# One-hots of a count block made two blocks ahead, half of them on GpSimd, with 128-column stationaries, in a graph layer kernel

## The chip, the cores and the metric

The kernel runs on one NeuronCore of one Trainium2 chip. The metric is the device time of one execution in microseconds (us), lower being better. A NeuronCore has TensorE (PE in the rows; its weight loads are PEld), VectorE (DVE), ScalarE (ACT), GpSimd (POOL) and SyncE (SP, which only issues DMAs here).

## What is computed

A graph transformer layer over 625 nodes of 512 features, cut to what matters:

```python
xn  = layernorm(x)                                   # [625, 512]
gnn = relu(xn @ W_self[node_type] + b_self[node_type]
           + segment_sum(xn[src] @ W_rel[edge_type] + b_rel[edge_type], dst))   # 10625 edges, 3 types
mix = linear_attention(xn, Wqkv, temperature) @ Wproj.T + bproj                 # 8 heads of 64
x   = x + gnn + mix
out = x + switch_ffn(layernorm(x))                   # 16 experts, capacity 46
```

## The kernel before

The 625 nodes are five tiles (`NT`) of 125 rows (`T`). Transposed activations lie in `xhi`/`xlo` with 128 columns for each tile, of which 125 are filled. Matrices are split into two fp16 parts, so a product of one tile by one matrix (`split_product`, L668) is 12 matmuls of 512 columns: tasks `("mm", m, t)` for k, v, q and the relation matrices r0 to r2, and `("self", t, r)` for the self matrices. The attention output `("y", t)` has the same size. `("turn", m, kc)` transposes a quarter of a matrix with four matmuls, after which ScalarE makes its high part and VectorE its low part; `("direct", m, h)` does this without a transpose. Products go round three PSUM banks (`mr`), transposes round three others (`tr`), and a bank is reused when its last reader is done.

**Edges.** The sum over edges is a product with a count matrix A[source and type, destination], held in `at_sb`. A is built in 20 blocks ("windows", `("win", w)`) of 32 destinations. For one window the edges sorted by destination are fetched from a scratch tensor in HBM to `wkeys`, as 5 groups of 128 edges. VectorE turns each group into two one-hots (`onehots`, L1068): a row one-hot `onehot_l` [128 x 125] (L1071) and a code one-hot `onehot_h` [128 x 480] (L1072), both by comparing `iota_s` with a number per partition. TensorE multiplies and adds the five pairs (`window`, L679, matmul L682) into one of two banks `abank`, and ScalarE copies the bank to `at_sb` (L944). Both one-hots have two buffers. Before that VectorE computes tiles, rows, windows, keys and counts from the edge list (`edge_tiles`, `edge_keys`, `edge_counts`, L1015 to L1053: six pieces `("edge", i)`), a `("count",)` matmul adds the counts over partitions, `edge_limits` makes the offsets (`s_lim`), and GpSimd fetches the keys of each window with one DMA (L606). Afterwards `("agg", t, part)` multiplies A by the relation products `xr` (L814); the experts follow.

**Order.** The list `TASKS` (L221 to L279), written by hand, sets the order on TensorE, ScalarE and VectorE alike: each engine walks it and does its own share of each task in that order. VectorE's share of a product is its low part or its add (L1134, L1098, L1161), that of `("den", t)` is the attention denominator (L1152 to L1157), that of `("win", w)` is the ten one-hot instructions. GpSimd has its own program: constants, DMAs of small inputs, four adds for the keys' sum (L576), five adds of `bproj` (L583), the scratch and window DMAs, and then small DMAs of bias rows (L613 to L618) that the first `agg` waits for (`s_brows`).

Of the kernel before, what the change touches and what calls it, by code (L numbers as in the profile page):

```python
# [5 lines left out]
def gps_layer_kernel(  # L6
# [78 lines left out]
    with ctx:  # L85
# [3 lines left out]
        def sem(name):  # L89
            return ctx.enter_context(nc.semaphore(name))  # L90
# [54 lines left out]
        onehot_l = sb("onehot_l", [P, 2, J, P], F16)  # L145
# [64 lines left out]
        def expert(e):  # L210
# [11 lines left out]
        TASKS += [("mm", "k", 0), ("x", 2), ("mm", "k", 1), ("x", 3), V[0], ("mm", "k", 2), ("x", 4), V[1],  # L222
                  ("mm", "k", 3), V[2], V[3], EDGE[0], ("mm", "k", 4), EDGE[1]]
# [5 lines left out]
        TASKS += [("mm", "r0", 0), *R1, ("mm", "r0", 1), DEN[0], ("mm", "r0", 2), DEN[1], ("mm", "r0", 3), DEN[2],  # L229
                  ("mm", "r0", 4), DEN[3], ("mm", "r1", 0), DEN[4], ("mm", "r1", 1), QT[0], R2[0], WINS[3],  # L230
                  ("mm", "r1", 2), QT[1], QT[2], WINS[4], ("mm", "r1", 3), QT[3], R2[1], WINS[5], ("mm", "r1", 4),
                  WINS[6]]
        TASKS += [("ot", g) for g in range(HP)] + [QT[4], ("mm", "r2", 0), WINS[7], ("ot", HP)]
        TASKS += weave(tiles("y"), S[0:4] + WINS[8:10])
        TASKS += [("mm", "r2", 1), S[4], ("order",), ("sw",), ("mm", "r2", 2), WINS[10], E0[0], ("mm", "r2", 3),
                  S[5], WINS[11], E0[1], ("mm", "r2", 4), WINS[12], E0[2]]
        SELF = [("self", t, r) for t in range(NT) for r in range(NTY)]
        TASKS += weave(SELF, [E0[3]] + WINS[13:15] + E1[0:1] + WINS[15:17] + E1[1:2] + WINS[17:19] + E1[2:3]
                       + WINS[19:] + E1[3:4])
# [165 lines left out]
        s_oh = sem("onehots_ready")  # L405
        s_ohf = sem("onehots_free")
# [72 lines left out]
        def window_bank(b):  # L479

            return abank[b][0:T + 1, 0:HW]
# [45 lines left out]
        def _(pool):  # L527
            steps = [0]

            def link(ins):  # L530
# [6 lines left out]
                                    pattern=[[-1, P]], channel_multiplier=1).then_inc(s_const, 1)  # L537
            nc.gpsimd.memset(qnT.rearrange("p g (t c) -> p g t c", c=P)[:, :, :, T:P], 0.0).then_inc(s_const, 1)
# [32 lines left out]
            nc.gpsimd.memset(onehot_l[:, :, :, T:T + 1], 1.0).then_inc(s_const, 1)  # L571
# [84 lines left out]
        def _(pe):  # L656
# [22 lines left out]
            def window(b, o, first, final):  # L679

                for j in range(J):
                    last = nc.tensor.matmul(window_bank(b), onehot_l[:, o, j, 0:T + 1], onehot_h[:, o, j, :],  # L682
# [5 lines left out]
            for task in TASKS:  # L688
# [11 lines left out]
                elif kind == "mm":  # L700
                    m = task[1]
                    if m == "k":
                        tr.wait_emptied(pe, ("x", i))
# [10 lines left out]
                elif kind == "win":  # L714
# [7 lines left out]
                    window(i % 2, i % 2, True, True).then_inc(s_ohf, 1)  # L722
# [43 lines left out]
                elif kind == "y":  # L766
# [6 lines left out]
                    cols = slice(i * P, i * P + T)  # L773
                    for g in range(HP):
                        for n, (part, w) in enumerate(((0, hi_of("p")), (0, lo_of("p")), (1, hi_of("p")))):
                            last = nc.tensor.matmul(mr.bank(task)[0:T, :], oT[:, part, g, cols], w[:, g, :],  # L776
                                                    start=(g == 0 and n == 0), stop=(g == HP - 1 and n == 2))
                    last.then_inc(mr.filled, 1)
                elif kind == "general":

                    with pe.If(ordered < 1):
                        with pe.Fori(0, NW) as w:
                            pe.wait_ge(s_gabf, w + 1)
                            for o in range(2):
                                pe.wait_ge(s_goh, w * NG + o + 1)
                                window(0, o, o == 0, False).then_inc(s_gohf, 1)
                            with pe.Fori(1, NG // 2) as gp:
                                for o in range(2):
                                    pe.wait_ge(s_goh, w * NG + gp * 2 + o + 1)
                                    window(0, o, False, False).then_inc(s_gohf, 1)  # L790
# [10 lines left out]
                elif kind == "agg":  # L801
# [9 lines left out]
                    for n in range(i * count, (i + 1) * count):  # L811
                        held = T + 2 if n % NT == 0 else T + 1
                        for part in range(2):
                            last = nc.tensor.matmul(mr.bank(u)[0:T, :], at_sb[0:held, n, t * P:t * P + T],  # L814
# [52 lines left out]
        def _(act):  # L867
# [3 lines left out]
            for task in TASKS:  # L871
# [65 lines left out]
                elif kind == "win":  # L937
# [6 lines left out]
                    nc.scalar.activation(window_rows(i), window_bank(i % 2).rearrange("p (s r d) -> p s r d", s=NT, r=R),  # L944
                                         ACT.Copy).then_inc(s_abf, 1)
                elif kind == "general":

                    with act.If(ordered < 1):
                        act.sem_inc(s_gabf, 1)
                        with act.Fori(0, NW) as w:  # L950
                            act.wait_ge(s_gohf, (w + 1) * NG + 2)
                            nc.scalar.activation(window_rows(w),
                                                 window_bank(0).rearrange("p (s r d) -> p s r d", s=NT, r=R),
# [20 lines left out]
        def _(dve):  # L974
# [40 lines left out]
            def edge_tiles():  # L1015

                link(V.memset(cnt[:], 0.0))
                dve.wait_ge(s_edge, 5 * 16)
                link(V.tensor_copy(ef[0:EP], edges[0:EP]))
                ends = ef[0:EP, 0:2, :]  # L1020
                link(V.tensor_scalar(etile[0:EP], ends, float(T), None, ALU.is_ge))
                for t in range(2, NT):
                    link(V.scalar_tensor_tensor(out=etile[0:EP], in0=ends, scalar=float(t * T), in1=etile[0:EP],
                                                op0=ALU.is_ge, op1=ALU.add))
                link(V.scalar_tensor_tensor(out=erow[0:EP], in0=etile[0:EP], scalar=-float(T), in1=ends, op0=ALU.mult,
# [298 lines left out]
```

## Time and profile before

| | us |
|---|---|
| median of 3 runs | 443.58 (440.88 to 445.6) |
| the profiled execution | 440.72 |
| its span, first to last instruction | 438.9 |
| PE busy in the span | 323.6 (74%) |
| PEld busy | 212.3 (48%) |
| DVE busy | 230.6 (53%) |
| ACT busy | 122.3 (28%) |
| POOL busy | 76.7 (17%) |
| mean granted clock of TensorE | 0.892 of full speed |

Busy time is an average over stages with different limits. Matmuls are pipelined and their recorded durations overlap (one of 512 columns is drawn 0.38 us long and the next starts 0.215 us after it), so costs are read from the distance of starts. The time that a change is worth in a stage is read from the wait that ends last there.

### The profile page before, as it was taken

Reading aid. Unit: us, or ns where it says so; the run is one execution under the profiler, and the core shown is the slowest. Engines: PE = TensorE matmul, PEld = TensorE weight load, DVE = VectorE, ACT = ScalarE, POOL = GpSimd, SP = SyncE. Lnnn points to the kernel's source line nnn. Section 1 sums busy time; section 2 is a strip of 40 time slices with the busy share of each in tenths; the row PEclk is TensorE's granted clock in tenths of the full one; section 3 lists DMA queues with packets and bytes.
Section 4 is the critical chain, followed back from the end, with each engine's and each line's share of the span. In section 5 each row is a group of like instructions: output and inputs, shape, how many; then the busy total and the mean of one; then the engine's idle time right before and its main releaser. Section 6 shows DMA issues by size and latency. Waiting matters only on the chain.

```text
span 438.9 us, 4568 instructions
## 1 busy us (share of the span) xinstructions
PE 323.6 (74%) x1557; PEld 212.3 (48%) x1557; DVE 230.6 (53%) x598; ACT 122.3 (28%) x209; POOL 76.7 (17%) x108
## 2 busy tenths in 40 slices
PE   1699786558936486676567777779999969999590
PEld 0476464335524244334344434446777655667360
DVE  4727944235953345524433322532677976597481
ACT  1433104113213135002222101112333352556260
POOL 8216703448000000000000000000000006301521
PEclk9799989689959889769889968899999987999897
DMA  7912312113200200500112000003432344356511
GB/s 227 243 76 96 108 7 92 9 14 95 93 1 0 96 1 0 191 1 1 44 52 96 1 0 0 1 0 98 98 125 71 130 153 142 97 167 202 146 22 17
DMA packets 18873, 33.07 MB, mean 75 GB/s; under 512 B 3235, under 2 KB 3393, under 8 KB 18852
## 3 DMA queue, kind: packets, MB, share of 16 engines
q1 hardware_dynamic: 15316, 29.83, 21.0%
q0 software_dynamic: 3536, 2.97, 4.3%
q8 instruction: 13, 0.21, 0.2%
q14 instruction: 8, 0.07, 0.1%
HBM read 30.55 MB, written 3.22 MB: 77 GB/s over the span
## 4 chain that ended last, share of the span: by engine, by line
PE 51%; DVE 28%; issue 6%; DMA 5%; ACT 4%; POOL 2%; SPq 1%; POOLq 1%; DVEq 0%; ACTq 0%
PE mbank L674 20%; PE abank L682 8%; PE mbank L814 7%; PE tbank L662 6%; DVE early L1072 5%; DVE onehot_l L1071 4%; PE mbank L776 4%; PE mbank L861 2%; DMA out_dram<-early,owner 2%; DVE xr L1134 1%; PE mbank L731 1%; DVE wlo L1085 1%; PE mbank L759 1%; DVE wlo L995 1%; DMA x_sb<-in_x_dram 1%
## 5 line engine op out<-in xcount | busy, mean ns | idle before, releaser
L682 PE MATMUL abank<-early,onehot_l 128*126 128x480 f16 x100 | 34.9, 499 | 75.1 <-DVE early L1072 75.1
L674 PE MATMUL mbank<-whi,xhi 128*125 128x512 f16 x180 | 73.7, 409 | 0.7 <-DVE early L1130 0.6
L674 PE MATMUL mbank<-wlo,xhi 128*125 128x512 f16 x180 | 72.8, 404 | 0.0
L674 PE MATMUL mbank<-whi,xlo 128*125 128x512 f16 x180 | 71.5, 397 | 0.0
L662 PE MATMUL tbank<-ident,stage 128*128 128x128 f32 x320 | 51.9, 292 | 19.2 <-DMA stage<-in_L_mix_Wqkv_dram 9.8
L682 PEld LDWEIGHTS abank<-early,onehot_l 128*126 128x126 f16 x100 | 15.9, 178 | 89.1 <-issue 86.9
L662 PEld LDWEIGHTS tbank<-ident,stage 128*128 128x128 f32 x320 | 42.6, 152 | 32.1 <-issue 22.6
L944 ACT ACTIVATE at_sb<-abank 126x480 f16<-126x480 f32 x20 | 11.4, 570 | 119.8 <-PE abank L682 119.8
L630 POOL MEMSET at_sb<- 32x1024 f16 x1 | 0.9, 946 | 241.0 <-PE mbank L814 241.0
L881 ACT ACTIVATE whi<-tbank 128x512 f16<-128x512 f32 x44 | 26.2, 598 | 47.8 <-PE tbank L662 47.7
L814 PE MATMUL mbank<-xr,at_sb 126*125 126x512 f16 (+1 forms) x150 | 35.8, 380 | 0.0
L995 DVE SCALAR_TENSOR_TENSOR wlo<-tbank,whi 128x512 f16<-128x512 f32 x44 | 29.3, 685 | 12.3 <-ACT whi L881 12.1
L674 PEld LDWEIGHTS mbank<-whi,xhi 128*125 128x125 f16 x180 | 26.8, 149 | 16.3 <-issue 4.1
L995 DVE SCALAR_TENSOR_TENSOR early<-tbank,early 128x512 f16<-128x512 f32 x20 | 13.5, 688 | 40.2 <-ACT early L881 40.1
L674 PEld LDWEIGHTS mbank<-whi,xlo 128*125 128x125 f16 x180 | 26.5, 147 | 16.6 <-issue 4.0
L1072 DVE TENSOR_SCALAR early<-iota_s,wkeys 128x480 f16<-128x480 f16 x100 | 34.0, 340 | 0.0
L674 PEld LDWEIGHTS mbank<-wlo,xhi 128*125 128x125 f16 x180 | 26.7, 148 | 14.4 <-issue 3.4
L1071 DVE TENSOR_SCALAR onehot_l<-iota_s,wkeys 128x125 f16<-128x125 f16 x100 | 25.6, 256 | 3.7 <-DMA wkeys<-key_scratch 3.7
L1134 DVE SCALAR_TENSOR_TENSOR xr<-mbank,xr 125x512 f16<-125x512 f32 x15 | 10.3, 688 | 32.2 <-ACT xr L921 32.2
L1098 DVE SCALAR_TENSOR_TENSOR xs<-mbank,nmask,xs 125x512 f32<-125x512 f32 x10 | 7.5, 751 | 33.6 <-PE mbank L674 33.6
L814 PEld LDWEIGHTS mbank<-xr,at_sb 126*125 126x125 f16 (+1 forms) x150 | 19.7, 137 | 8.8
L606 POOL DMA_DIRECT2D wkeys<-key_scratch x20 | 14.2, 710 | 30.7 <-issue 30.7
(201 smaller groups left out, 457.3 us busy)
## 6 DMA issues: line engine op xcount, KB each, us to landing
stage<-in_L_ffn_expert_w_dram SPq DMA_DIRECT2D x16, 1024.0 KB, 5.3
stage<-in_L_gnn_W_rel_dram SPq DMA_DIRECT2D x3, 1024.0 KB, 5.5
stage<-in_L_gnn_W_self_dram SPq DMA_DIRECT2D x3, 1024.0 KB, 5.2
stage<-in_L_mix_Wqkv_dram SPq DMA_DIRECT2D x2, 1024.0 KB, 15.8
x_sb<-in_x_dram SPq DMA_DIRECT2D x5, 224.0 KB
out_dram<-x_sb SPq DMA_DIRECT2D x5, 224.0 KB
stage<-in_L_mix_Wqkv_dram SPq DMA_DIRECT2D x4, 256.0 KB, 5.1
stage<-in_L_mix_Wproj_dram SPq DMA_DIRECT2D x1, 1024.0 KB, 5.2
```

What stands on the lines that cost most here:

```text
L606: pool.dma_start(wkeys[:, bass.ds(w, 1), :, :].rearrange("p w k j -> p (w k) j"), key_dram[:, bass.ds(start, GE)].rearrange("k (p j) -> p ...
L662: last = nc.tensor.transpose(tr.bank(task)[:, i, 0:n], chunk, ident[0:n, 0:n])
L674: last = nc.tensor.matmul(bank, lhs, rhs[:, kc, :], start=first, stop=(kc == KC - 1 and n == 2))
L682: last = nc.tensor.matmul(window_bank(b), onehot_l[:, o, j, 0:T + 1], onehot_h[:, o, j, :], start=(first and j == 0), stop=(final and j == ...
L776: last = nc.tensor.matmul(mr.bank(task)[0:T, :], oT[:, part, g, cols], w[:, g, :], start=(g == 0 and n == 0), stop=(g == HP - 1 and n == 2))
L814: last = nc.tensor.matmul(mr.bank(u)[0:T, :], at_sb[0:held, n, t * P:t * P + T], xr[0:held, part, n, :], start=(n == 0 and part == 0), sto ...
L881: ins = nc.scalar.activation(hi_of(task[1])[:, :, i * P:(i + 1) * P], bank[:], ACT.Copy, scale=WS)
L944: nc.scalar.activation(window_rows(i), window_bank(i % 2).rearrange("p (s r d) -> p s r d", s=NT, r=R), ACT.Copy).then_inc(s_abf, 1)
L995: V.scalar_tensor_tensor(out=low, in0=tr.bank(task)[:, :, 0:low.shape[2]], scalar=scale, in1=high, op0=ALU.mult, op1=ALU.subtract).then_in ...
L1071: V.tensor_scalar(onehot_l[:, o, j, 0:T], iota_s[:, 0:T], rows[:, j], None, ALU.is_equal)
L1072: last = V.tensor_scalar(onehot_h[:, o, j, :], iota_s[:, 0:HW], float(shift), codes[:, j], ALU.add, ALU.is_equal)
L1134: V.scalar_tensor_tensor(out=xr[0:T, 1, n, :], in0=mr.bank(task)[0:T, :], scalar=RS, in1=xr[0:T, 0, n, :], op0=ALU.mult, op1=ALU.subtract)\
```

## The change

- A new kind of task `("oh", w)` makes window w's code one-hots on VectorE. The helper `wins(a, b)` puts `("oh", w + 2)` right behind `("win", w)`; windows 0 and 1 have theirs ahead, behind `DEN[3]` and `DEN[4]`. For it VectorE waits until window w-2 has left TensorE (two buffers of `onehot_h`, as before).
- The row one-hots are made by GpSimd (`row_onehots`), into four buffers of `onehot_l`. Window w's wait for window w-4 to have left TensorE. They are put between the groups of window DMAs: DMAs of groups 0 and 1, rows of group 0, DMAs of group 2, rows of group 1, DMAs of group 3, rows of groups 2 and 3, and then the bias-row DMAs.
- TensorE waits for both (`s_oh`, `s_ohl`) at a window.
- No window stands any more among the q products. The first is now behind the second r1 product; the others are spread over r1, r2, y and the first 14 self products.
- The key work is nine pieces instead of six, from the second k product on. The count matmul, the limits and the bias work stand behind `ks` and `kv`.
- Stationaries of the products, windows, y and `agg` are 128 columns wide instead of 125 or 126, and 128 rows of the bank are written. GpSimd zeroes the pad columns of `xhi`, `xlo` and `onehot_l`.

```diff
-        onehot_l = sb("onehot_l", [P, 2, J, P], F16)
+        NL = 4
+        onehot_l = sb("onehot_l", [P, NL, J, P], F16)
...
-        EDGE = [("edge", i) for i in range(6)]
-        WINS = [("win", w) for w in range(NW)]
+        EDGE = [("edge", i) for i in range(9)]
+
+        def wins(a, b):
+
+            return [task for w in range(a, b) for task in [("win", w)] + [("oh", w + 2)] * (w + 2 < NW)]
+
...
-                  ("mm", "k", 3), V[2], V[3], EDGE[0], ("mm", "k", 4), EDGE[1]]
-        TASKS += [("mm", "v", 0), Q[0], EDGE[2], ("mm", "v", 1), Q[1], EDGE[3], ("mm", "v", 2), Q[2], EDGE[4],
-                  ("mm", "v", 3), Q[3], EDGE[5], ("mm", "v", 4), ("bias",), ("count",)]
-        TASKS += [("ks",), ("kv",), ("lim",)]
-        TASKS += [("mm", "q", 0), R0[0], ("mm", "q", 1), R0[1], PT[0], ("mm", "q", 2), PT[1], WINS[0],
-                  ("mm", "q", 3), PT[2], WINS[1], ("mm", "q", 4), PT[3], WINS[2]]
+        TASKS += [("mm", "k", 0), ("x", 2), ("mm", "k", 1), ("x", 3), V[0], EDGE[0], ("mm", "k", 2), ("x", 4), V[1],
+                  EDGE[1], ("mm", "k", 3), V[2], V[3], EDGE[2], ("mm", "k", 4), EDGE[3]]
+        TASKS += [EDGE[4], ("mm", "v", 0), Q[0], EDGE[5], ("mm", "v", 1), Q[1], EDGE[6], ("mm", "v", 2), Q[2], EDGE[7],
+                  ("mm", "v", 3), Q[3], EDGE[8], ("mm", "v", 4)]
+        TASKS += [("ks",), ("kv",), ("count",), ("lim",), ("bias",)]
+        TASKS += weave(tiles("mm", "q"), R0 + PT)
...
+                  ("mm", "r0", 4), DEN[3], ("oh", 0), ("mm", "r1", 0), DEN[4], ("oh", 1), ("mm", "r1", 1), QT[0],
+                  *wins(0, 1), R2[0], ("mm", "r1", 2), QT[1], QT[2], *wins(1, 2), ("mm", "r1", 3), QT[3], *wins(2, 3),
+                  R2[1], ("mm", "r1", 4), *wins(3, 4)]
+        TASKS += [("ot", g) for g in range(HP)] + [QT[4], ("mm", "r2", 0), *wins(4, 5), ("ot", HP)]
+        TASKS += [("y", 0), S[0], S[1], ("y", 1), *wins(5, 6), ("y", 2), S[2], *wins(6, 7), ("y", 3), S[3], *wins(7, 8),
+                  ("y", 4)]
+        TASKS += [("mm", "r2", 1), *wins(8, 9), S[4], ("order",), ("sw",), ("mm", "r2", 2), *wins(9, 10), E0[0],
+                  ("mm", "r2", 3), S[5], *wins(10, 11), E0[1], ("mm", "r2", 4), *wins(11, 12), E0[2]]
         SELF = [("self", t, r) for t in range(NT) for r in range(NTY)]
+        ROUNDS = [wins(w, w + 1) for w in range(12, NW)]
+        TASKS += [SELF[0], *ROUNDS[0], E0[3], SELF[1], *ROUNDS[1], SELF[2], E1[0], SELF[3], *ROUNDS[2], SELF[4], E1[1],
+                  SELF[5], *ROUNDS[3], SELF[6], *ROUNDS[4], SELF[7], E1[2], SELF[8], *ROUNDS[5], SELF[9], E1[3],
+                  SELF[10], *ROUNDS[6], SELF[11], SELF[12], *ROUNDS[7], SELF[13], SELF[14]]
...
+            for part in (xhi, xlo):
+                nc.gpsimd.memset(part[:].rearrange("p k (t c) -> p k t c", c=P)[:, :, :, T:P], 0.0)
...
+            def row_onehots(w):
+
+                if w >= NL:
+                    pool.wait_ge(s_ohf, w - NL + 1)
+                for j in range(J):
+                    last = nc.gpsimd.tensor_scalar(onehot_l[:, w % NL, j, 0:T], iota_s[:, 0:T], wkeys[:, w, 0, j:j + 1],
+                                                   None, ALU.is_equal)
+                last.then_inc(s_ohl, 1)
+
             for g in range(NW // WGROUP):
+                if g >= 2:
+                    pool.wait_ge(s_wk[g - 2], 16 * WGROUP)
+                    for w in range((g - 2) * WGROUP, (g - 1) * WGROUP):
+                        row_onehots(w)
                 with pool.Fori(g * WGROUP, (g + 1) * WGROUP) as w:
...
+            for g in range(NW // WGROUP - 2, NW // WGROUP):
+                pool.wait_ge(s_wk[g], 16 * WGROUP)
+                for w in range(g * WGROUP, (g + 1) * WGROUP):
+                    row_onehots(w)
...
-                bank, cols, first = mr.bank(task)[0:T, :], slice(t * P, t * P + T), True
+                bank, cols, first = mr.bank(task)[:], slice(t * P, (t + 1) * P), True
...
                     pe.wait_ge(s_oh, i + 1)
-                    window(i % 2, i % 2, True, True).then_inc(s_ohf, 1)
+                    pe.wait_ge(s_ohl, i + 1)
+                    window(i % 2, i % NL, i % 2, True, True).then_inc(s_ohf, 1)
...
-            def onehots(o, shift, rows, codes):
+            def code_onehots(o, shift, codes):
 
                 for j in range(J):
-                    V.tensor_scalar(onehot_l[:, o, j, 0:T], iota_s[:, 0:T], rows[:, j], None, ALU.is_equal)
                     last = V.tensor_scalar(onehot_h[:, o, j, :], iota_s[:, 0:HW], float(shift), codes[:, j], ALU.add,
                                            ALU.is_equal)
```

## Rows read from the trace of the kernel before

**Rows 1.** Waits of PE from 60 to 304.5 us: total us, times, longest.

```profile
PE abank L682 <- DVE early L1072: 75.1, 19, 7.7
```

**Rows 2.** Stretches: length, busy of PE, PEld, DVE, ACT, POOL; PEclk, DMA share, GB/s.

```profile
33.00:60.00 27.00, 21.94 (x109) 14.59 (x108) 23.28 (x72) 5.67 (x10) 15.06 (x18) 0.95 0.33 85
60.00:304.50 244.50, 169.44 (x709) 105.34 (x709) 101.93 (x295) 50.01 (x80) 23.11 (x40) 0.87 0.13 40
304.50:349.00 44.50, 44.50 (x267) 32.67 (x266) 32.74 (x88) 15.52 (x30) 0.00 (x0) 1.00 0.31 95
349.00:438.90 89.90, 68.05 (x390) 46.30 (x388) 56.46 (x114) 40.59 (x71) 23.92 (x20) 0.89 0.41 120
```

**Rows 3.** Timeline of one window among self products: start, us, instruction, idle before.

```profile
236.70 0.75 DVE L1098 SCALAR_TENSOR_TENSOR xs<-mbank,nmask,xs 125x512 f32<-125x512 f32 x1 [1.13 <-PE mbank L674]
237.37 0.25 DVE L1071 TENSOR_SCALAR onehot_l<-iota_s,wkeys 128x125 f16<-128x125 f16 x1
...
239.19 0.34 DVE L1072 TENSOR_SCALAR early<-iota_s,wkeys 128x480 f16<-128x480 f16 x1
239.68 1.20 PE L682 MATMUL abank<-early,onehot_l 128*126 128x480 f16 x5 [3.02 <-DVE early L1072]
240.71 0.38 PE L674 MATMUL mbank<-whi,xhi 128*125 128x512 f16 x1
```

**Rows 4.** Chain of waits: a product at full and one at low clock.

```profile
27.57 2.59 PE mbank L674 x12
...
91.97 4.20 PE mbank L674 x12
```

**Rows 5.** Groups by line and shape: count, busy us, mean ns, idle before.

```profile
L1072 DVE TENSOR_SCALAR early<-iota_s,wkeys 128x480 f16<-128x480 f16 x100 | 34.0, 340 | 0.0
...
L1071 DVE TENSOR_SCALAR onehot_l<-iota_s,wkeys 128x125 f16<-128x125 f16 x100 | 25.6, 256 | 3.7 <-DMA wkeys<-key_scratch 3.7
L1085 DVE SCALAR_TENSOR_TENSOR wlo<-stage,whi 128x1024 f16<-128x1024 f32 x12 | 14.5, 1220 | 4.5 <-ACT whi L908 4.5
...
L589 POOL TENSOR_SCALAR_AFFINE_SELECT tri<-ones 128x128 f16<-128x128 f16 x1 | 0.3, 292 | 0.1
...
L583 POOL TENSOR_TENSOR x_sb<-x_sb,at_sb 125x512 f32<-125x512 f32 x5 | 6.3, 1293 | 0.3 <-POOL xs L576 0.3
```

**Rows 6.** Timeline of DVE and POOL during the key work.

```profile
36.78 1.08 DVE L1023 SCALAR_TENSOR_TENSOR at_sb<-at_sb 125x170 f32<-125x170 f32 x3
...
37.86 1.26 POOL L576 TENSOR_TENSOR xs<-xs,early 125x512 f32<-125x512 f32 x1 [2.19 <-ACT early L924]
37.90 1.42 DVE L1025 SCALAR_TENSOR_TENSOR at_sb<-at_sb 125x170 f32<-125x170 f32 x1
...
42.09 1.22 DVE L1035 SCALAR_TENSOR_TENSOR at_sb<-at_sb 125x85 f32<-125x85 f32 x1
```

**Rows 7.** Timeline of DVE and POOL at the start of the kernel.

```profile
11.72 2.14 DVE L1011 TENSOR_SCALAR sd<-sd 125x5 f32<-125x5 f32 x1
...
13.70 0.23 POOL L571 MEMSET onehot_l<- 128x10 f16 x1
```

**Rows 8.** Waits of PE from 33 to 60 us.

```profile
PE abank L748 <- DVE cnt L1053: 4.5, 1, 4.5
```

**Rows 9.** Chain of waits: VectorE's start of two denominator rounds.

```profile
108.03 0.68 DVE xr L1134
...
111.20 0.60 DVE xr L1134
```

**Rows 10.** Groups by line and shape: the window DMAs on POOL, then the bias rows.

```profile
L606 POOL DMA_DIRECT2D wkeys<-key_scratch x20 | 14.2, 710 | 30.7 <-issue 30.7
...
L613 POOL DMA_DIRECT2D xr<-brow_hi x3 | 1.7, 555 | 0.0
```

**Rows 11.** Timeline: POOL's first window DMA.

```profile
69.19 0.71 POOL L606 DMA_DIRECT2D wkeys<-key_scratch  x1 [14.87 <-issue]
```

**Rows 12.** Groups by line and shape: weight loads of 125 and of 128 columns.

```profile
L674 PEld LDWEIGHTS mbank<-whi,xhi 128*125 128x125 f16 x180 | 26.8, 149 | 16.3 <-issue 4.1 <-DVE early L1130 0.8 <-DVE xlo L995 0.5
...
L847 PEld LDWEIGHTS tbank<-early 125*128 125x128 f16 x80 | 8.2, 106 | 8.4 <-issue 4.0
```

More of the change, by code:

```diff
@@ L405, in gps_layer_kernel @@
         s_oh = sem("onehots_ready")
+        s_ohl = sem("row_onehots_ready")
         s_ohf = sem("onehots_free")
@@ L677, in split_product, with window @@
                 last.then_inc(mr.filled, 1)
-            def window(b, o, first, final):
+            def window(b, l, o, first, final):
                 for j in range(J):
-                    last = nc.tensor.matmul(window_bank(b), onehot_l[:, o, j, 0:T + 1], onehot_h[:, o, j, :],
+                    last = nc.tensor.matmul(window_bank(b), onehot_l[:, l, j, :], onehot_h[:, o, j, :],
                                             start=(first and j == 0), stop=(final and j == J - 1),
@@ L772, in _ @@
                     mr.wait_free(pe, task)
-                    cols = slice(i * P, i * P + T)
+                    cols = slice(i * P, (i + 1) * P)
                     for g in range(HP):
                         for n, (part, w) in enumerate(((0, hi_of("p")), (0, lo_of("p")), (1, hi_of("p")))):
-                            last = nc.tensor.matmul(mr.bank(task)[0:T, :], oT[:, part, g, cols], w[:, g, :],
+                            last = nc.tensor.matmul(mr.bank(task)[:], oT[:, part, g, cols], w[:, g, :],
                                                     start=(g == 0 and n == 0), stop=(g == HP - 1 and n == 2))
@@ L813, in _ @@
                         for part in range(2):
-                            last = nc.tensor.matmul(mr.bank(u)[0:T, :], at_sb[0:held, n, t * P:t * P + T],
+                            last = nc.tensor.matmul(mr.bank(u)[:], at_sb[0:held, n, t * P:(t + 1) * P],
                                                     xr[0:held, part, n, :], start=(n == 0 and part == 0),
@@ L1013, in _, with edge_tiles, edge_windows @@
                                    op1=ALU.mult).then_inc(s_norm, 1)
[L1015 to L1019, printed above, removed]
+            def edge_tiles(final):
                 ends = ef[0:EP, 0:2, :]
-                link(V.tensor_scalar(etile[0:EP], ends, float(T), None, ALU.is_ge))
-                for t in range(2, NT):
+                if not final:
+                    link(V.memset(cnt[:], 0.0))
+                    dve.wait_ge(s_edge, 5 * 16)
+                    link(V.tensor_copy(ef[0:EP], edges[0:EP]))
+                    link(V.tensor_scalar(etile[0:EP], ends, float(T), None, ALU.is_ge))
+                for t in range(3, NT) if final else range(2, 3):
                     link(V.scalar_tensor_tensor(out=etile[0:EP], in0=ends, scalar=float(t * T), in1=etile[0:EP],
                                                 op0=ALU.is_ge, op1=ALU.add))
-                link(V.scalar_tensor_tensor(out=erow[0:EP], in0=etile[0:EP], scalar=-float(T), in1=ends, op0=ALU.mult,
-                                            op1=ALU.add))
-            def edge_keys():
-                row, win, key = erow[0:EP, 1, :], ewin[0:EP, :], ekey[0:EP, :]
+                if final:
+                    link(V.scalar_tensor_tensor(out=erow[0:EP], in0=etile[0:EP], scalar=-float(T), in1=ends,
+                                                op0=ALU.mult, op1=ALU.add))
+            def edge_windows():
+                row, win = erow[0:EP, 1, :], ewin[0:EP, :]
                 link(V.tensor_scalar(win, row, float(WIN), None, ALU.is_ge))
@@ L1034, in edge_keys @@
                                                 op1=ALU.add))
-                link(V.scalar_tensor_tensor(out=key, in0=win, scalar=float(HW - WIN), in1=row, op0=ALU.mult,
-                                            op1=ALU.add))
+            def edge_keys():
+                key = ekey[0:EP, :]
+                link(V.scalar_tensor_tensor(out=key, in0=ewin[0:EP, :], scalar=float(HW - WIN), in1=erow[0:EP, 1, :],
+                                            op0=ALU.mult, op1=ALU.add))
                 for part, step in ((etile[0:EP, 1, :], HW * P // WIN), (etile[0:EP, 0, :], R * WIN),
@@ L1045, in edge_counts @@
             def edge_counts(part):
-                for w in range(part * WGROUP, min((part + 1) * WGROUP, NW - 1)):
+                for w in range(part * 4, min(part * 4 + 4, NW - 1)):
                     upto = (w + 1) * WIN // P * T + (w + 1) * WIN % P
@@ L1050, in edge_counts @@
                                          ALU.add, accum_out=cnt[0:EP, w:w + 1]))
-                if part == NW // WGROUP - 1:
+                if part == NW // 4 - 1:
                     link(V.tensor_tensor(cmp[0:EP, 0, :], ef[0:EP, 1, :], ef[0:EP, 2, :], ALU.is_gt))
@@ L1169, in _ @@
                     ordered = dve.value_load(limi[0:1, NW:NW + 1], min_val=0, max_val=1)
-                elif kind == "win":
+                elif kind == "oh":
                     if i == 0:
@@ L1189, in _ @@
                                     kg = gkeys[:, :, bass.ds(gp * 2 + o, 1), :]
-                                    onehots(o, 0, kg[:, 0].rearrange("p w j -> p j w"),
-                                            kg[:, 1].rearrange("p w j -> p j w")).then_inc(s_goh, 1)
+                                    for j in range(J):
+                                        V.tensor_scalar(onehot_l[:, o, j, 0:T], iota_s[:, 0:T], kg[:, 0, :, j], None,
+                                                        ALU.is_equal)
+                                    code_onehots(o, 0, kg[:, 1].rearrange("p w j -> p j w")).then_inc(s_goh, 1)
                             dve.wait_ge(s_goh, (w + 1) * NG)
```

37 lines of the change are left out of this document (15 added, 22 removed).

## The prediction

> **What bounds the kernel now.** I read the groups of the page first, where the window matmuls L682 have the largest idle time before any group of TensorE, then the waits of PE by stretch, the table of stretches, and one period on the timeline. From 60 to 304.5 us PE is busy 169.4 of 244.5 us [rows 2], and all of the idle 75.1 us stands before windows, in 19 waits for VectorE's last one-hot [rows 1]. The timeline shows why [rows 3]: VectorE walks the same list as TensorE, so it starts a window's one-hots only after it has emptied the product in front. VectorE takes from 236.70 to 237.37 to empty it, ten one-hots run from there to 239.5, and TensorE idles 3.02 us. There is a second price. A product takes 2.59 us at the full clock and 4.20 us where the clock is partly granted [rows 4], and the mean granted clock of this stretch is 0.87; in the next one, where PE never idles, it is 1.00 [rows 2].
>
> **How much work TensorE has there.** At full clock a product is 2.59 us, a window 1.03 us (239.68 to 240.71) [rows 3] and a turn, a third of a product's 12 matmuls at a quarter of the width in two passes, about 0.43 us. From 60 us to the first `agg` there are 40 products (103.6), 20 windows (20.6), 17 turns and the small sw (7.6), the `ot` matmuls (eight wide and eight narrow fp32 ones, about 4.3) and the rest of `kv` (4.3): 140.4 us, against 244.5 used. Of the 104 us between, 75.1 is idle. The busy 169.4 exceeds the work by 29.0; some 4 of that is the drawn tail of the last matmul before each of the 19 waits (0.38 minus 0.215 each, rounded up), so about 25 is low clock.
>
> **Part by part.**
>
> 1. *Windows two ahead.* Code one-hots of window w+2 start when window w leaves TensorE and are needed one product, one window and one product later, at least 2.59 + 1.03 + 2.59 = 6.2 us. VectorE's code one-hots step 0.25 us (from the first short one at 237.37 to the fifth long one at 239.19 are four pairs and a short one; with 0.16 for a short one, a pair is 0.42 and the long one in it 0.25 [rows 3]): 1.25 us for five. Hence no wait from window 2 on. This takes the 75.1 us away, apart from what stays at window 0.
>
> 2. *Row one-hots on GpSimd.* No row shows this operation there. Nearest by shape is the fp16 select of 128x128, 292 ns; the far bound is the two-input add of 125x512, 1293 ns, which by elements would be 0.32 us for 125 [rows 5]. I take 0.3 us: 1.5 us for a window, four windows ahead. It can't be nothing, as fills alone take 0.23 [rows 7]. But VectorE and GpSimd hinder each other here. Three VectorE instructions took 1.08 us together while GpSimd was idle; during a GpSimd add of 1.26 one of the same shape took 1.42, and the next, during other adds, 1.22 [rows 6]. Both one-hots are now released by the same event (window w done frees code buffer w+2 and row buffer w+4), so I let them alternate: 5 x (0.25 + 0.3) = 2.75 us of VectorE for each window, against 2.1 before. The shortest distance between windows is a product and a window, 3.6 us, so TensorE stays ahead only in y, where VectorE also has an L1161 (0.69) and a half matrix (1.22) [rows 5], 4.7 us against 3.6 for three windows. That backlog of about 3 us is less than the 6.2 us of lead.
>
>    The Trainium skill (SBUF — State Buffer, Who interferes with whom) states that a 2-port VectorE instruction and a GpSimd one take a shared port pair as an exclusive lock, the later one blocking fully. The trace agrees: the small VectorE operations took as long as GpSimd's add. By that rule alone moving half of the one-hots would win VectorE nothing; by the step above that doesn't matter as long as the one-hots have cover.
>
> 3. *The start of the windows.* The windows no longer stand in q, so q runs 5 products and four turns, 14.7 us, from about 55.4 + 4.3 = 59.7 (part 5) to 74.4. VectorE becomes the chain then: the r1 halves (2 x 1.22) and five denominators with an emptied product each, 3.17 us a round [rows 9], with `("oh", 0)` behind the fourth. From r0's first product at 77.0 plus two evacuations (1.3) it is 78.3 + 2.4 + 4 x 3.17 + 1.25 = 94.6, against TensorE at window 0 after 5 + 2 products and a turn, 74.4 + 18.6 = 93.0. GpSimd's first 20 row one-hots fall into this stretch and block up to 6 us of it; I take 3. So window 0 waits about 94.6 + 3 - 93.0 = 4.6 us, and low clock behind it costs about 2 (in the 4 of the sum). Window 1's one-hots (one denominator and 1.25 us later) come as TensorE reaches it.
>
> 4. *GpSimd's queue.* Rows 0 to 3 wait behind ten window DMAs, 1.5 us each ((14.2 + 30.7 - 14.9)/20) [rows 10, 11]. The first was at 69.2 and will be at about 64, so they are issued by 79 and the rows done by 86: early enough. DMAs of groups 2 and 3 now wait for windows 0 and 5; their keys are needed ten windows later. The 15 bias-row DMAs (at most 0.555 us each, 8.3) [rows 10] stood at 100 us and move behind the last row one-hots, which need window 15. After that TensorE has nine self products and four windows left, 27 us, against 1.5 + 8.3 + 2 for landing: hidden. Without that cover `agg` would be late by the difference.
>
> 5. *Key work and count.* PE idles 27.0 - 21.9 = 5.1 us from 33 to 60 [rows 2], 4.5 of it at the count matmul, which waits for VectorE's counts [rows 8], the rest because an emptied v product came late behind blocked key work. Starting earlier and counting behind `kv` removes both: 5.1 us. VectorE has the room, 23.3 of 27.0 busy there, part of it blocked time.
>
> 6. *Fills.* L1011 (2.14 us for a 5-column operation, on the chain) ends as GpSimd's run of fills ends [rows 7]. Three more fills lengthen that run by at most 3 x 0.23; I take 0.5 us, all on the path.
>
> 7. *128 columns.* A step of 0.215 us covers a weight load of 0.149, and the load of a 128-column fp16 stationary is shorter still, 0.106 [rows 12]. I cost it at nothing; if the first load of each group counted, it would gain 0.04 x 60, 2.5 us.
>
>    The Trainium skill (TensorE: Matmul & The Clock Gate, Weight-path perf modes) has 128 weights in fp16 load about twice as fast; the shorter row for the wider load agrees. Under hidden loads it gives no other time than the sum.
>
> **The sum.** From 60 - 5.1 + 0.5 = 55.4 us, 140.4 of work ends at 195.8. Add 4.6 for window 0, 1.5 where `ot` waits for banks behind window 3's successors on VectorE, and 4 of low clock that stays: 205.9 instead of 304.5, 98.6 less. The 134.4 us behind it have no windows and are left as they are [rows 2]. Span 340.3, and 1.8 around it: 342.1. The median of the runs was 2.9 over the profiled one, so 345; I add 2 for small waits at the list's new joints: **347 us**.
>
> **Rivals.**
>
> *GpSimd's one-hot is dear (A).* If it costs 1.29 us and VectorE alternates with it, each window takes VectorE 5 x (1.29 + 0.25) + 0.7 = 8.4 us. Eighteen windows behind the first two are then 151 us instead of TensorE's 97: 54 more, 401. For it speaks only that the operation is unseen and that blocking of that length was seen [rows 6]; against it the 292 ns row [rows 5]. Values between give 350 to 400.
>
> *VectorE's order keeps a stall (B).* The buffer wait sits in VectorE's queue with the next product's emptying behind it, and that with turns and halves. If each window keeps 1 us, with its clock, it is 20 us and a few more: 368. For it: VectorE would be busy about 60% of the stretch in bursts; against it: three banks.
>
> *The other side (C).* Slower than before needs GpSimd to be the bound outright: 100 row one-hots from 79 us on must outlast 304.5 us, so 2.3 us each, 1.8 times the longest add. Then 1% slower is 448, from 2.3 us on.
>
> *Nothing comes of it (D).* The wait at L682 changes its releaser to GpSimd at the old length; that needs 2.2 us each, about 443.
>
> **Chances.** Forecast 0.68 (own range 337 to 360: the low end takes lock, `ot`, and kept clock as nothing), A 0.12, B 0.15, C 0.03, D 0.02. The range 337 to 376 takes in the forecast and B and the lower part of A. One per cent either way is about what a measurement of this kernel can tell from no change: faster 0.95, same 0.02, slower 0.03.
>
> **What would show it.** Right: PE idle before L682 falls from 75 to under 10 us, nearly all at window 0; granted clock over 0.95 from 60 us to the first `agg`; first `agg` near 206; row one-hots near 0.3 us; `kv` 5 us earlier. Wrong: row one-hots over 0.6 us, code one-hots stretched well past 0.34, windows that wait for GpSimd, or a first `agg` that waits for `s_brows`.

## The result, and the profile after

The changed kernel takes 334.59 us in the median (330.35 to 335.52), against 443.87 for the kernel before on the same chip: a ratio of 0.751 [0.743, 0.760]. Predicted were 347 us and a range of 337 to 376, so it is faster as forecast, and 2.4 us below the low end. The profiled execution took 334.48, with a span of 332.9. Executions of one kernel can differ by more than 1.5%: every ratio here compares only the faster ones of both kernels, and every median takes in all.

The page's line of busy times, then its groups of the one-hots on GpSimd and VectorE, of the window matmuls and of one weight load (the last column is the idle time before the group, with its releaser):

```profile
PE 295.9 (89%) x1557; PEld 169.9 (51%) x1557; DVE 215.7 (65%) x498; ACT 122.0 (37%) x209; POOL 145.9 (44%) x211
L619 POOL TENSOR_SCALAR onehot_l<-iota_s,wkeys 128x125 f16<-128x125 f16 x100 | 68.7, 704 | 19.2 <-PE abank L711 19.0
L1108 DVE TENSOR_SCALAR early<-iota_s,wkeys 128x480 f16<-128x480 f16 x100 | 35.4, 417 | 6.5 <-PE abank L711 6.4
L711 PE MATMUL abank<-early,onehot_l 128*128 128x480 f16 x100 | 23.8, 369 | 2.4 <-issue 2.4
L703 PEld LDWEIGHTS mbank<-whi,xlo 128*128 128x128 f16 x180 | 17.8, 99 | 22.1 <-issue 1.4
```

The window matmuls (L711, before L682) have 2.4 us of idle time ahead of them where 75.1 stood [rows 1]. A row one-hot on GpSimd (L619) costs 0.70 us, and the code one-hots (L1108) went from a mean of 340 ns [rows 5] to 417. The stretches again (columns as in [rows 2]), cut at the first product of q, the first `agg` and 44.5 us behind it:

```profile
33.00:55.60 22.60, 22.59 (x131) 13.70 (x130) 13.86 (x58) 4.59 (x9) 14.34 (x17) 1.00 0.40 102
55.60:197.30 141.70, 138.54 (x675) 67.94 (x674) 95.18 (x202) 49.73 (x80) 92.09 (x140) 0.99 0.23 69
197.30:241.80 44.50, 44.50 (x267) 27.37 (x266) 32.75 (x88) 15.51 (x30) 0.00 (x0) 1.00 0.30 95
241.80:332.90 91.10, 69.44 (x390) 47.85 (x388) 56.25 (x114) 40.59 (x71) 23.91 (x20) 0.86 0.41 119
```

TensorE is busy in 138.5 of the 141.7 us up to the first `agg`, at a granted clock of 0.99. The first `agg` stands at 197.3 instead of 304.5. Behind it little has moved: 135.6 us against 134.4. All waits of PE in the second stretch:

```profile
PE abank L711 <- issue: 2.4, 1, 2.4
PE mbank L790 <- DVE early L1203: 0.8, 1, 0.8
```

The first is window 0. The trace names no releaser there, but the timeline of VectorE does: the code one-hots of window 0 end at 91.3, where TensorE starts.

```profile
89.10 0.69 DVE L1195 TENSOR_TENSOR early<-early,den 125x512 f32<-125x512 f32 x1
89.71 1.59 DVE L1108 TENSOR_SCALAR early<-iota_s,wkeys 128x480 f16<-128x480 f16 x5
```

Pieces of the chain of waits, where the start, the joint at `ks`, `kv` and the count (L779), and window 0 can be read:

```profile
17.97 3.98 PE mbank L703 x12
...
50.05 0.86 PE mbank L770 x2
50.92 4.70 PE mbank L762 x40
55.62 0.13 PE abank L779 x2
55.76 5.19 PE mbank L703 x24
...
89.02 2.39 issue
91.41 1.44 PE abank L711 x5
```

`ks` (L770) and `kv` (L762) took 0.86 + 4.70 us. Before, behind the 4.5 us wait for the counts [rows 8], the same matmuls stood in the chain like this:

```profile
57.42 1.67 PE mbank L739 x2
59.09 5.42 PE mbank L731 x40
```

### The profile page after: what moved, and what is told of

It reads as the page before. It is cut to its first block, busy times and chain, and to the rows that moved or that the text cites. A ratio compares the mean times of both kernels' runs of the same rounds, so it can differ in the third digit from the quotient of the medians.

```text
span 332.9 us, 4597 instructions
## 1 busy us (share of the span) xinstructions
PE 295.9 (89%) x1557; PEld 169.9 (51%) x1557; DVE 215.7 (65%) x498; ACT 122.0 (37%) x209; POOL 145.9 (44%) x211
## 4 chain that ended last, share of the span: by engine, by line
PE 72%; DVE 10%; DMA 6%; issue 4%; POOL 2%; ACT 2%; SPq 2%; POOLq 1%; ACTq 0%
PE mbank L703 35%; PE tbank L691 10%; PE mbank L845 9%; PE abank L711 6%; PE mbank L807 4%; PE mbank L892 3%; DMA out_dram<-early,owner 2%; PE mbank L762 1%; DMA x_sb<-in_x_dram 1%; DVE early L1108 1%; DMA out_dram<-x_sb 1%; PE abank L858 1%; POOL owner_scratch L667 1%; DVE early L1328 1%; SPq L504 1%
## 5 line engine op out<-in xcount | busy, mean ns | idle before, releaser
L619 POOL TENSOR_SCALAR onehot_l<-iota_s,wkeys 128x125 f16<-128x125 f16 x100 | 68.7, 704 | 19.2 <-PE abank L711 19.0
L703 PE MATMUL mbank<-whi,xhi 128*128 128x512 f16 x180 | 69.5, 386 | 0.1
L703 PE MATMUL mbank<-wlo,xhi 128*128 128x512 f16 x180 | 69.3, 385 | 0.0
L703 PE MATMUL mbank<-whi,xlo 128*128 128x512 f16 x180 | 69.2, 385 | 0.0
L1108 DVE TENSOR_SCALAR early<-iota_s,wkeys 128x480 f16<-128x480 f16 x100 | 35.4, 417 | 6.5 <-PE abank L711 6.4
L845 PE MATMUL mbank<-xr,at_sb 126*128 126x512 f16 (+1 forms) x150 | 35.7, 379 | 0.0
L703 PEld LDWEIGHTS mbank<-whi,xlo 128*128 128x128 f16 x180 | 17.8, 99 | 22.1 <-issue 1.4
L703 PEld LDWEIGHTS mbank<-whi,xhi 128*128 128x128 f16 x180 | 17.9, 99 | 19.6 <-issue 1.6
L703 PEld LDWEIGHTS mbank<-wlo,xhi 128*128 128x128 f16 x180 | 17.8, 99 | 19.4 <-issue 1.4
L711 PE MATMUL abank<-early,onehot_l 128*128 128x480 f16 x100 | 23.8, 369 | 2.4 <-issue 2.4
L845 PEld LDWEIGHTS mbank<-xr,at_sb 126*128 126x128 f16 (+1 forms) x150 | 14.6, 99 | 13.3
```

The lines of the kernel that those rows point to most:

```text
L619: last = nc.gpsimd.tensor_scalar(onehot_l[:, w % NL, j, 0:T], iota_s[:, 0:T], wkeys[:, w, 0, j:j + 1], None, ALU.is_equal)
L703: last = nc.tensor.matmul(bank, lhs, rhs[:, kc, :], start=first, stop=(kc == KC - 1 and n == 2))
L711: last = nc.tensor.matmul(window_bank(b), onehot_l[:, l, j, :], onehot_h[:, o, j, :], start=(first and j == 0), stop=(final and j == J - 1 ...
L845: last = nc.tensor.matmul(mr.bank(u)[:], at_sb[0:held, n, t * P:(t + 1) * P], xr[0:held, part, n, :], start=(n == 0 and part == 0), stop=( ...
L1108: last = V.tensor_scalar(onehot_h[:, o, j, :], iota_s[:, 0:HW], float(shift), codes[:, j], ALU.add, ALU.is_equal)
```

## The experiments

Theory 1 was: the windows waited because VectorE made a window's one-hots only after emptying the product in front, and making the code one-hots two windows ahead takes the wait away; GpSimd is no bound at its measured 0.70 us because it has more than five microseconds for each window; the key pieces are worth about the 4.5 us wait. The rivals gave the gain to the relief of VectorE by GpSimd, or to the new task list itself.

**What takes the stall away.** Three kernels, the first two with the changed list:

```diff
 e2_codes_in_place (row one-hots stay on GpSimd)
-            return [... for task in [("win", w)] + [("oh", w + 2)] * (w + 2 < NW)]
+            return [... for task in [("oh", w), ("win", w)]]
 e11_list_only: the same, and the row one-hots in VectorE's "oh" task
+                    for j in range(J):
+                        V.tensor_scalar(onehot_l[:, i % NL, j, 0:T], iota_s[:, 0:T], wkeys[:, i, 0, j:j + 1], None,
+                                        ALU.is_equal)
 e3_before_two_ahead: the kernel before, with this behind its list, and "oh" instead of "win" on VectorE
+        TASKS = [new for task in TASKS
+                 for new in ([("oh", 0), ("oh", 1)] if task == WINS[0] else []) + [task]
+                 + ([("oh", task[1] + 2)] if task[0] == "win" and task[1] + 2 < NW else [])]
```

> The changed kernel with each window's code one-hots made at the window itself instead of two ahead; row one-hots stay on GpSimd, all else as changed. Theory 1: every window waits again for VectorE to empty the product (0.6) and for five code one-hots (1.25 to 1.6 us), about 2.2 us, and the clock falls behind it: 20 x 2.2 = 44 us plus 10 to 20 of low clock, 385 to 400 us. Theory 2: the half taken by GpSimd already leaves VectorE short enough: under 360 us.

> The changed kernel's list, nine key pieces and 128 columns, but with both one-hots of each window made on VectorE at the window itself, as before the change: everything but the two ahead and GpSimd. Theory 1: each window costs the old 3.02 us of idle and low clock; only the start (8 us) and the better cover of the denominators (windows 0 to 2 no longer stop the q products: up to 8 us) are gained: 0.93 to 0.96 of the kernel before, 415 to 430 us. Theory 2 (the new places of the windows carry a real part): under 400 us.

> The kernel before with one edit: one-hot tasks split from the windows and put two windows ahead, both halves on VectorE, 125 columns, windows still among the q products and six key pieces. Theory 1: the 75.1 us before windows fall to those of the first windows (keys arrive at 78 us, window 0 still waits about 7 us, VectorE's denominators hold a few us), and clock comes back: 345 to 360 us. Theory 2: 380 us or more, because the list's rearrangement is needed too.

Measured: e2 389.72 us, 0.873 [0.866, 0.880] of before; e11 424.10, 0.945 [0.933, 0.957]; e3 357.22, 0.798 [0.791, 0.806]. The profiled executions took 396.67, 419.57 and 352.3 us. The waits of PE up to the first `agg`, in e2, e11 and e3 (from 33 us in the last):

```profile
PE abank L711 <- DVE early L1108: 40.9, 16, 4.4
PE abank L711 <- issue: 7.9, 2, 5.8
```

```profile
PE abank L703 <- DVE early L1099: 60.4, 18, 6.3
```

```profile
PE abank L685 <- DVE early L1075: 7.8, 1, 7.8
PE abank L751 <- DVE cnt L1056: 4.5, 1, 4.5
```

With the one-hots in place the waits stand before nearly every window, GpSimd or not; moving the five row one-hots away makes them shorter (e11 to e2, 0.945 to 0.873) and leaves them standing. With them two ahead on VectorE alone, the list of before keeps one window wait, at window 0. So the lookahead by itself brings a fifth of the time (ratio 0.798), and all parts together a quarter (0.751). The new list, with its key pieces and 128 columns but without lookahead, brings 5.5%. What the trace of e3 has more than that of the changed kernel is the count wait, the 7.8 us before window 0, and a granted clock of 0.94 instead of 0.99 between 55.6 and 197.3 us. Of these only the count wait was tried by itself (e4 below); what the new places of the windows are worth on top of the lookahead was not.

**One window or two ahead.** `("oh", w + 1)` behind `("win", w)`, and only window 0's ahead of all:

> The changed kernel with each window's code one-hots one window ahead instead of two (behind the window in front; row one-hots stay on GpSimd). VectorE then has a product, 2.59 us, for 1.6 us of one-hots without waiting for a buffer first. Theory (what counts is only that they no longer stand behind the product's emptying): within 1% of the changed kernel. Rival (two windows of lead are needed, as VectorE carries a backlog in the y and r2 stretches): 1 to 2 us of idle before a third of the windows, 340 to 355 us.

Measured: 334.35 us, 0.755 [0.748, 0.761], first `agg` at 197.1. It can't be told from the changed kernel. With the row one-hots on GpSimd, a lead of one product and one window is enough and the second is reserve; with both on VectorE only two windows ahead was tried.

**What GpSimd is worth.** The row one-hots back on VectorE, two ahead as the code one-hots, and otherwise the changed kernel; run twice:

> The changed kernel with the row one-hots back on VectorE, inside the same tasks two windows ahead; GpSimd makes none. Theory 1 (the place in VectorE's list gives the gain, GpSimd's help is cover that isn't needed): VectorE has 5 x 0.42 = 2.1 us for each window, less than the 3.6 us between windows, so within 1% of 334.6 us, PE idle before windows under 8 us. Theory 2 (taking half of the one-hots off VectorE gives a good part): idle of 1 us or more before most windows, 350 to 365 us.

> The kernel of the first experiment again (row one-hots on VectorE, two windows ahead), timed in more rounds: its first agg stood at 195.6 us against 197.3 in the changed kernel, yet its median came out at 341. Theory A (the difference is in the tail, whose code is the same, and comes from that one execution): ratio to the kernel before 0.75 to 0.755. Theory B (something real): ratio 0.76 or more again, and the tail behind the first agg over 140 us again.

Measured: 340.95 us (334.25 to 344.82) and 339.87 (331.75 to 342.86), 5 to 6 over the changed kernel. The shortest execution of each (334.25 and 331.75) is level with the changed kernel; the other eight took 338.2 to 344.8, and both traces are of such longer ones. So the times by themselves don't show that this kernel is slower. The waits of PE up to the first `agg` are 5.0 us in both traces, 3.1 of them before windows, against 3.2 in the changed kernel: that is theory 1's idle under 8 us. The first `agg` stands at 195.6 and 199.6, where the changed kernel has 197.3 and, run again, 197.6. All that these two executions take longer lies behind it, in tasks that the edit does not touch: 143.2 and 141.5 us against 135.6, as theory B of the repeat had it. The chain of waits there, in e9 and in the changed kernel:

```profile
271.16 4.05 DMA owner_scratch<-token,slots
...
275.51 5.74 DMA owner<-owner_scratch
```

```profile
269.58 2.15 DMA owner_scratch<-token,slots
...
272.03 2.84 DMA owner<-owner_scratch
```

In e9 the 8 KB read of the owners is issued 0.14 us behind a 1 MB load of expert weights (275.37) and takes 5.74 us; in the changed kernel it goes 1.9 us ahead of that load (273.91) and takes 2.84. That the read leaves first is not enough. In e1 it leaves at 272.30, 0.17 us ahead of the load (272.47), and takes 6.01:

```profile
267.13 4.87 DMA owner_scratch<-token,slots
272.30 6.01 DMA owner<-owner_scratch
```

TensorE pays for it, in e9 from 270 to 290 us with the wait below, where the changed kernel has 1.6:

```profile
PE tbank L683 <- DVE early L1017: 6.5, 1, 6.5
```

The last run gives e9's kernel one edit in SyncE's queue:

```diff
+                if m == f"e{EX - 4}":
+                    sp.wait_ge(s_own, 16)
```

> Row one-hots on VectorE as in the first and ninth experiment, and SyncE issues the 1 MB load of expert 12 only when the 8 KB owner table has been read back. In the ninth that load was issued at 275.37 us, 0.14 us ahead of the table's read at 275.51, which took 5.7 us instead of 2.8, and PE waited 6.5 us for VectorE behind it; in the changed kernel the read left 1.9 us ahead of the load. Theory (the 5 to 7 us by which these kernels are slower in the tail are this meeting): the read takes about 2.8 us, the PE wait shrinks to 3 to 4 us, the tail to 138 to 139 us, ratio 0.75 to 0.755. Rival (the tail is longer for another reason): ratio 0.76 or more and the tail over 141 us.

Measured: 336.27 us, 0.767 [0.755, 0.779] of before. In its trace the read is back at 2.85 us, and the tail is 138.1:

```profile
268.03 3.85 DMA owner_scratch<-token,slots
...
272.19 2.85 DMA owner<-owner_scratch
```

```profile
PE tbank L685 <- DVE early L1019: 3.6, 2, 3.3
```

So this meeting of the two transfers accounts for about 3 of the 6 us between the traces. The read, the wait and the tail came out as the theory had them, but the ratio, 0.767, lies where the rival had it, and its interval is too wide to say by the times that e12 is faster than e9. The scatter ahead of the read still takes 3.85 us instead of 2.15; that makes 1.7 more and wasn't tried. It took 3.85 to 4.90 us in the four kernels that have GpSimd's one-hots taken out of the changed kernel (e1, e9, e11, e12), and 2.10 to 2.64 in the ten other traces. The kernel before and e3 are among the ten, and they too make the row one-hots on VectorE, so VectorE's having them is not enough for the longer scatter. What stands is that behind the lookahead GpSimd's part brought no gain at the windows that these runs can tell from none. What in this edit lengthens the scatter, and moves the read and the load next to each other 75 us later, stays open.

**When GpSimd would bind.** Each set of row one-hots made twice:

> The changed kernel with GpSimd making every row one-hot twice, so 2 x 3.1 + 0.3 = 6.4 us a window instead of 3.1; nothing else altered. The windows come 5.2 us apart on TensorE. Theory 1 (GpSimd's work has cover and then becomes the bound): rows of 20 windows and 10 DMAs from 75 us on end near 75 + 128 + 15 + some 5 = 223 us, and the bias-row DMAs behind them land 10 us later, so the first agg is at about 230 instead of 197 us: 360 to 370 us. Theory 2 (four windows of lead swallow it): within 2% of the changed kernel. Theory 3 (the shared access of VectorE and GpSimd is dear): VectorE's code one-hots grow past 0.6 us each, 375 us or more.

Measured: 363.65 us, 0.816 [0.806, 0.825]. Its waits of PE up to the first `agg`:

```profile
PE abank L715 <- POOL onehot_l L623: 21.0, 7, 7.0
```

The time is in theory 1's range, with the first `agg` at 226.7. GpSimd now needs 5 x (0.69 + 0.65) = 6.7 us for a window, and the windows of the changed kernel stand 5.3 us apart (20 from 91.4 to 197.3). At one set, 3.1 to 3.5 us, GpSimd has the cover that theory 1 gives it. The code one-hots averaged 386 ns here, less than the 417 of the changed kernel, although GpSimd worked nearly twice as long.

**The key work in six pieces**, with bias and count ahead of `ks` and `kv`, as before:

> The changed kernel with the key work as before (six pieces at their old places, bias and count ahead of ks and kv). In the two traces the first q product moved from 64.3 to 55.6 us, 8.7 us: 5.1 of idle, 1.4 of low clock in ks and kv behind the idle, 0.6 for the count matmul, 1.7 from the start and the clock of the first product. Theory 1: 5.1 + 1.4 + 0.6 come back, about 7 us slower than changed, 341 to 343 us. Rival: VectorE's work is only put elsewhere and the q products hide it: within 1% of 334.6.

Measured: 339.66 us, 0.761 [0.755, 0.767]: 5.1 us over the changed kernel. The wait of PE and the chain of waits at the joint:

```profile
PE abank L779 <- DVE cnt L1090: 4.5, 1, 4.5
```

```profile
52.84 0.59 PE abank L779 x2
53.43 1.89 PE mbank L770 x2
55.31 6.36 PE mbank L762 x40
61.67 5.18 PE mbank L703 x24
```

The wait costs more than itself: behind it `ks`, `kv` and the count matmuls take 8.84 us, against 5.69 in the changed kernel, at a granted clock of 0.70 from 55.3 to 61.67. Wait and clock are 7.6 us there, theory 1's 7, but the first `agg` is only 4.2 us later (201.5 against 197.3), with a start 1.2 us earlier. So theory 1 had the joint right and the whole 2 us too dear, and the rival's 1% is passed.

**125 or 128 columns.** Products, windows, y and `agg` on 125-column stationaries again:

> The changed kernel with stationaries of 125 and 126 columns again (products, windows, y, agg). Step 7 of the prediction: loads lie under 0.215 us steps whether they take 0.10 or 0.14 us, so within 1% of the changed kernel, at most 2.5 us slower. Rival: 128 columns give a real part of the gain that the prediction missed (12 us): 4 us or more slower.

Measured: 334.97 us, 0.752 [0.743, 0.760]. A product's weight load takes 140 ns instead of 99, and the time does not differ by more than these runs scatter:

```profile
L703 PEld LDWEIGHTS mbank<-whi,xhi 128*125 128x125 f16 x180 | 25.2, 140 | 13.3 <-issue 1.3
```

**A better version?** `("oh", 0)` ahead of `DEN[3]`, `("oh", 1)` ahead of `DEN[4]`, and GpSimd's constants and fills (`row_index`, `attn`, `onesf`, `iota_s`, `onehot_l`) behind its wait for the last x tile, beside the changed kernel run again:

> The changed kernel with two moves: code one-hots of window 0 ahead of the fourth denominator and of window 1 ahead of the fifth, and GpSimd's row_index, attn, onesf, iota_s and onehot_l fills behind its wait for the last transposed x tile. Theory: window 0's wait of 2.4 us and the 1.4 us of low clock behind it go, and the VectorE normalisation instruction that took 1.70 instead of 0.54 us beside the fills gets back 1 us on the path: 3 to 5 us faster than the changed kernel. Rival: denominators come later by 1.6 us each and the wait moves to the turn of q: within 1%.

> The changed kernel unaltered, for comparison with the three others of this call on the same chip: 0.75 of the kernel before, about 335 us; no theory differs.

Measured: 331.96 us, 0.749 [0.744, 0.754], against 333.31, 0.751 [0.746, 0.755]. The issue wait before window 0 shrinks to 0.2 us, a wait of 1.1 for VectorE's one-hots takes part of its place, and others move to the evacuations:

```profile
PE abank L711 <- DVE early L1108: 1.1, 1, 1.1
PE mbank L790 <- DVE early L1203: 1.0, 1, 1.0
PE abank L711 <- issue: 0.2, 1, 0.2
```

The theory's 3 to 5 us did not come: the 1.35 us lie within the rival's 1% and within the intervals. It may be a little faster; these runs don't tell it apart.

## Why the prediction came out as it did

The sign and the main mechanism (VectorE made the one-hots in place, behind the product) were right, and rivals A to D did not happen. What failed is the sum, and in it three terms, all too dear: the start of q at 59.7 us, with the low clock behind the count wait put at nothing; the waits and low clock from there to the first `agg`; and the 4.9 us added at the end. The alternation of VectorE and GpSimd in part 2 failed as a mechanism. The size was off by 347 - 334.6 = 12.4 us, which the profiled executions split like this:

| step | predicted | measured | us |
|---|---|---|---|
| first q product (parts 5, 6) | 59.7 | 55.6 | 4.1 |
| from there to the first `agg` (parts 1, 3) | 146.2 | 141.7 | 4.5 |
| behind it | 134.4 | 135.6 | -1.2 |
| "joints" | 2 | none found | 2.0 |
| around the span | 1.8 | 1.6 | 0.2 |
| median over the profiled run | 2.9 | 0.1 | 2.8 |

**Part 5 was right as far as it went, and incomplete.** The count wait is gone, and e4 brings back 4.5 us of it at the same place. The prediction took 5.1 us off and kept the clock of before behind it, without a reason: this is the first step that failed. Of the 4.1 us, 1.5 are `ks` and `kv` (7.09 against 5.56), which no longer run at a low clock; 1.2 are the first product (5.21 at 18.48 us before, 3.98 here). The prediction priced low clock behind the windows, and it did not price it ahead of 60 us.

**Part 6 came out 1 us the other way, within what the start wanders by.** It charged 0.5 us to the path for GpSimd's longer fills. The 2.14 us operation of [rows 7] is L1042 now, and takes 0.17; the next one stands still in its place:

```profile
11.53 0.17 DVE L1042 TENSOR_SCALAR sd<-sd 125x5 f32<-125x5 f32 x1
11.73 0.17 DVE L1043 SCALAR_TENSOR_TENSOR sd<-mv,sd 125x5 f32<-125x5 f32 x1
11.81 1.70 DVE L1137 TENSOR_SCALAR xs<-x_sb,mv,sd 125x512 f32<-125x512 f32 x1
```

The first product starts 0.5 us earlier here (17.97 against 18.48), but e5, the same kernel, starts it at 18.88, and e4 and e6 at about 16.75. The start wanders by some 2 us, so this part, its sign included, can't be read from one trace.

**Part 1, the lookahead, was right.** No window from window 1 on waits, and VectorE needs a group of code one-hots in about 1.6 us, inside its lead. e10 shows that one window of lead would have done.

**Part 2 mis-sized the row one-hot, with no effect.** It took 0.3 us from a 128x128 select and measured 0.60 in the median and 0.70 in the mean, within the bounds. It can be seen here, first the 20 of windows 0 to 3 beside VectorE's fp32 work, then one window among self products:

```profile
74.40 16.51 POOL L619 TENSOR_SCALAR onehot_l<-iota_s,wkeys 128x125 f16<-128x125 f16 x20
...
162.22 1.61 DVE L1108 TENSOR_SCALAR early<-iota_s,wkeys 128x480 f16<-128x480 f16 x5 [2.22 <-PE abank L711]
162.28 3.15 POOL L619 TENSOR_SCALAR onehot_l<-iota_s,wkeys 128x125 f16<-128x125 f16 x5 [3.50 <-PE abank L711]
```

"Over 0.6 us" was named as a sign that the prediction was wrong. It was a sign without a price: 3.15 us of work has a cover of 5.3. The alternation failed too. VectorE and GpSimd were both released at 162.2, and VectorE's five took 1.61 us while GpSimd's took 3.15; by the rule of part 2 they would have taken at least 5 x (0.25 + 0.63) = 4.4. Without GpSimd beside them such a group takes 1.35 us, here in e1:

```profile
114.24 1.35 DVE L1099 TENSOR_SCALAR early<-iota_s,wkeys 128x480 f16<-128x480 f16 x5
```

So the price is about a quarter of a microsecond in a usual window. It is more in some (the longest groups took 2.8 and 2.95). This also answers rival A: its 401 us came from this rule at 1.29 us for a one-hot, and e7, with 1.34 for each, took 364.

**Part 3 mis-sized the start of the windows.** Window 0 waited 2.4 us instead of 4.6. The forecast of VectorE's chain was 94.6 + 3, and its one-hots ended at 91.3; TensorE arrived at 89.0, not 93.0. Both are mostly q's earlier start (3.9). The other 2.4 us of VectorE are most likely the 3 taken for blocking; no run takes them apart. The wait before `ot` (L790) was 0.8 instead of 1.5, and of the 4 us of low clock, 141.7 - 136.1 of work - 3.2 of waits leave 2.4 at most. So the 4.5 us of this row are 2.2 at window 0, 0.7 at `ot` and 1.6 of low clock.

**Part 4 and part 7 were right in what they priced.** No window waited for GpSimd or a window DMA, though the rows of windows 0 to 3 ended at 90.9 and not by 86, the bias rows stayed hidden, and e6 gives 128 columns nothing.

**The two additions at the end were the weakest terms.** The 2 us for joints rested on no row. The 2.9 us for the median over the profiled run was one kernel's chance: in the changed kernel it is 0.1, and in e5 the profiled execution lies 3.0 over the median. The low end of the range, 337, is said to take lock, `ot` and clock as nothing; that sum gives 347 - 3 - 1.5 - 4 = 338.5, and it keeps 59.7 as q's start and these two terms. The time fell below both.

## What to carry to other kernels

If one engine walks the same list as TensorE and makes its operands in place, move the making one window ahead before moving it to another engine: the order by itself was worth 0.20 of the time, and behind it the other engine added nothing at the windows that can be told from none. Without the lookahead the other engine was worth 0.07 (e11 to e2). When a TensorE wait is taken away, take the low clock behind it away too, wherever in the kernel it is (here 4.5 us of wait had some 3 behind them at the joint, of which a part was won back later). An operation on a side engine that costs twice what was thought matters only from the distance of its uses on: work out that distance first.

## What the runs showed of the hardware that was not expected

- GpSimd's compare of 128x125 fp16 with a number for each partition took 0.60 us in the median, and 0.83 beside VectorE's fp32 work: twice the 0.32 that the add of [rows 5] gives by elements.
- VectorE's fp16 compare and GpSimd's ran side by side with little loss (1.61 us against 1.35), where fp32 operations with two inputs had stood still for the length of a GpSimd add [rows 6]. The Trainium skill (SBUF — State Buffer, Who interferes with whom) states an exclusive lock in which the later one blocks fully, for VectorE instructions in a 2-port mode or, against GpSimd's reads, with two inputs in SBUF. [Rows 6] agree with it. If the compare, which has one such input, runs in a 2-port mode, the pair at 162.22 us does not; its mode does not stand in the trace.
- An 8 KB read issued 0.14 us behind a 1 MB load took 5.74 us, and one issued 0.17 us ahead of such a load 6.01. Issued 1.9 us ahead, or with the load held back until it had landed (e12), it took 2.84 and 2.85: the load's being close by, on either side, was what cost.
- A 128-column weight load took 99 ns and a 125-column one 140, without a difference in the kernel's time that the runs could tell (334.97 us against 333.31 on the same chip).
